# Two sets of row maxima in the first attention of a two-layer block

### What does this kernel compute?

```python
def _L0_attn_ref(x, q_w1, q_b1, q_w2, q_b2, k_w1, k_b1, k_w2, k_b2, v_w1, v_b1, v_w2, v_b2, proj_w, proj_b):
    ...
    q = split_heads(_mlp(x, q_w1, q_b1, q_w2, q_b2))
    k = split_heads(_mlp(x, k_w1, k_b1, k_w2, k_b2))
    v = split_heads(_mlp(x, v_w1, v_b1, v_w2, v_b2))
    attn = jnp.einsum('bhqd,bhkd->bhqk', q, k) * scale
    attn = jax.nn.softmax(attn, axis=-1)
    out = jnp.einsum('bhqk,bhkd->bhqd', attn, v)
    ...
x = L0_attn_x
xn = _layernorm(x, axis=-1)
s = _L0_attn_ref(xn, ...)
g = _silu(_L0_ffn_ref(xn, ...))
x = x + s * g
```

### What was edited?

`mx` gets two sides, one for heads of even number and one for heads of odd number. VectorE's first reduction of head h+2 moves ahead of the negation of head h+1's maxima. TensorE's turn moves from behind score 9 and its weighing to behind score 10 and the maxima's tile that goes with it. The loops of TensorE and VectorE take two heads in a pass, with the side fixed at build time, and head 1 stands ahead of the loop beside head 0.

```diff
@@ -467,7 +467,7 @@
                 with ExitStack() as ctx:
                     va_cur = sb("va_cur", [P, NT, 32], ctx=ctx)
                     pt = sb("pt", [P, NT, 512], ctx=ctx)
-                    mx = sb("mx", [P, NT], ctx=ctx)
+                    mx = sb("mx", [P, 2, NT], ctx=ctx)
                     nm = sb("nm", [NT, 2, P], BF16, ctx=ctx)
                     nm32 = sb("nm32", [NT, P], ctx=ctx)
                     ot_sb = sb("ot_sb", [P, 512], ctx=ctx)
@@ -520,10 +520,10 @@
                                                           start=True, stop=True)
                                 mm.then_inc(sm_ready, 1)
 
-                            def turn_max(h, use):
+                            def turn_max(h, side, use):
                                 pe.wait_ge(maxes_ready, h + 1)
                                 pe.wait_ge(misc_free, use)
-                                nc.tensor.transpose(misc[0:NT, 0:P], mx[:], ident[:]).then_inc(turn_ready, 1)
+                                nc.tensor.transpose(misc[0:NT, 0:P], mx[:, side, :], ident[:]).then_inc(turn_ready, 1)
 
                             def score(h, qc, kt):
                                 pe.wait_ge(st_free, (h * QC + qc) * NT + kt + 1)
@@ -554,7 +554,7 @@
                                                           d32[:, 0:DH0 + 1], start=True, stop=True)
                                 mm.then_inc(nat_ready, 1)
 
-                            def head(h, first, one_on, two_on):
+                            def head(h, side, first, one_on, two_on):
 
                                 for s in range(QC * NT):
                                     score(h, s // NT, s % NT)
@@ -570,8 +570,8 @@
                                         weigh(h, 0, 0)
                                     if s == 9:
                                         weigh(h, 0, 1)
-                                        if one_on:
-                                            turn_max(h + 1, 3 * h + 2)
+                                    if s == 10 and one_on:
+                                        turn_max(h + 1, 1 - side, 3 * h + 2)
                                     if s == 12:
                                         natural(h, 0, 3 * h + 2 + one_on)
                                     if s == 13:
@@ -582,12 +582,14 @@
                             for qt in range(HALF):
                                 score_max(1, qt)
                                 if qt == 0:
-                                    turn_max(0, 1)
-                            head(0, True, 1, 1)
-                            with pe.Fori(1, H - 2) as h:
-                                head(h, False, 1, 1)
-                            head(H - 2, False, 1, 0)
-                            head(H - 1, False, 0, 0)
+                                    turn_max(0, 0, 1)
+                            head(0, 0, True, 1, 1)
+                            head(1, 1, False, 1, 1)
+                            with pe.Fori(1, H // 2 - 1) as two:
+                                for side in range(2):
+                                    head(2 * two + side, side, False, 1, 1)
+                            head(H - 2, 0, False, 1, 0)
+                            head(H - 1, 1, False, 0, 0)
                             weigh(H - 1, 1, 1)
                             natural(H - 1, 1, 3 * H)
 
@@ -619,9 +621,9 @@
                             dve.sem_inc(st_free, 2)
                             dve.sem_inc(misc_free, 1)
 
-                            def row_max(h, qt):
+                            def row_max(h, side, qt):
                                 dve.wait_ge(sm_ready, h * NT + qt + 1)
-                                ins = nc.vector.reduce_max(mx[:, qt:qt + 1], sm[:, qt % 2, :], AX_X)
+                                ins = nc.vector.reduce_max(mx[:, side, qt:qt + 1], sm[:, qt % 2, :], AX_X)
                                 ins.then_inc(sm_free, 1)
 
                             def maxes(h):
@@ -648,39 +650,41 @@
                                                         rec[:].unsqueeze(2).to_broadcast([P, 4, DH0]),
                                                         ALU.mult).then_inc(misc_free, 1)
 
-                            def head(h, first, one_on, two_on):
+                            def head(h, side, first, one_on, two_on):
 
                                 if one_on:
-                                    row_max(h + 1, HALF)
-                                if one_on:
-                                    row_max(h + 1, HALF + 1)
-                                    row_max(h + 1, HALF + 2)
+                                    row_max(h + 1, 1 - side, HALF)
+                                    row_max(h + 1, 1 - side, HALF + 1)
+                                    row_max(h + 1, 1 - side, HALF + 2)
                                 if not first:
                                     normalise(h - 1, 1)
                                 if one_on:
-                                    row_max(h + 1, HALF + 3)
+                                    row_max(h + 1, 1 - side, HALF + 3)
                                     maxes(h + 1)
+                                if two_on:
+                                    row_max(h + 2, side, 0)
                                 if one_on:
                                     negate(h + 1)
                                 if two_on:
-                                    row_max(h + 2, 0)
-                                    row_max(h + 2, 1)
-                                    row_max(h + 2, 2)
+                                    row_max(h + 2, side, 1)
+                                    row_max(h + 2, side, 2)
                                 normalise(h, 0)
                                 if two_on:
-                                    row_max(h + 2, 3)
+                                    row_max(h + 2, side, 3)
 
                             for qt in range(NT):
-                                row_max(0, qt)
+                                row_max(0, 0, qt)
                             maxes(0)
                             negate(0)
                             for qt in range(HALF):
-                                row_max(1, qt)
-                            head(0, True, 1, 1)
-                            with dve.Fori(1, H - 2) as h:
-                                head(h, False, 1, 1)
-                            head(H - 2, False, 1, 0)
-                            head(H - 1, False, 0, 0)
+                                row_max(1, 1, qt)
+                            head(0, 0, True, 1, 1)
+                            head(1, 1, False, 1, 1)
+                            with dve.Fori(1, H // 2 - 1) as two:
+                                for side in range(2):
+                                    head(2 * two + side, side, False, 1, 1)
+                            head(H - 2, 0, False, 1, 0)
+                            head(H - 1, 1, False, 0, 0)
                             normalise(H - 1, 1)
```

### Where does the old version spend its time?

One profiled execution on the slowest core, in us unless ns is written; L12 is line 12 of the kernel. 1 busy time (PEld: TensorE's weight loads), 2 busy tenths in 40 slices (PEclk: granted clock), 3 DMA queues, 4 the chain that ended last, 5 costly groups with the idle time before them and its releaser, 6 DMA issues. The chain is left out here.

```text
span 3201.6 us, 55161 instructions
## 1 busy us (share of the span) xinstructions
PE 2282.7 (71%) x15932; PEld 1173.4 (37%) x15932; DVE 2015.9 (63%) x7925; ACT 1684.3 (53%) x3681; POOL 849.1 (27%) x3207
## 2 busy tenths in 40 slices
PE   2389986966677776776472999679567777777765
PEld 1223334123444443445341233222334444444454
DVE  4156642429888888878321656324498889878881
ACT  2135552222677777877220455422247778778761
POOL 1000000000666554434010000000036655544430
PEclk9758886875688888888786788789557888988878
DMA  2500002012233343432134000111223333334302
GB/s 69 72 7 0 0 0 55 19 60 67 78 92 111 104 116 107 121 108 57 38 104 63 1 0 0 28 27 59 50 70 86 100 106 114 111 106 123 106 11 97
DMA packets 192643, 211.80 MB, mean 66 GB/s; under 512 B 75992, under 2 KB 168296, under 8 KB 191848
## 3 DMA queue, kind: packets, MB, share of 16 engines
q1 hardware_dynamic: 192360, 208.52, 24.5%
HBM read 112.40 MB, written 95.94 MB: 65 GB/s over the span
## 5 line engine op out<-in xcount | busy, mean ns | idle before, releaser
L1469 PE MATMUL pc<-mix,ex 128*128 128x128 f32 (+2 forms) x2560 | 503.1, 340 | 440.5 <-ACT aT L1580 234.4
L1469 PEld LDWEIGHTS pc<-mix,ex 128*128 128x128 f32 (+2 forms) x2560 | 373.1, 216 | 677.3 <-DVE mix L1745 236.4
L624 DVE TENSOR_REDUCE mx<-sm 128x1 f32<-128x1024 f32 x256 | 303.6, 1216 | 283.0 <-PE sm L517 282.9
L602 ACT ACTIVATE pt<-st 128x512 f32<-128x512 f32 x512 | 294.9, 601 | 281.5 <-PE st L532 278.3
L1449 PE MATMUL pb<-dots,kron_pre 128*128 128x116 f32 (+40 forms) x784 | 377.2, 602 | 58.0 <-DMA dots<-dots_dram 57.0
L1543 ACT ACTIVATE junk<-xs,bound 128x212 bf16<-128x212 f32 (+44 forms) x416 | 336.6, 809 | 23.2 <-POOL bound L1347 23.1
L1580 ACT COPY aT<-pc 68x128 f32<-68x128 f32 (+4 forms) x704 | 233.2, 338 | 143.7 <-PE pc L1469 141.6
L517 PE MATMUL sm<-ksp,qsp 72*128 (+1 forms) x512 | 193.1, 467 | 151.7 <-DVEq L618 119.2
L1705 DVE MAX8 seg<-wk 128x8 f32<-128x26 f32 (+61 forms) x1664 | 243.4, 224 | 0.0
L1555 ACT ACTIVATE below<-xs,bound 128x212 bf16<-128x212 f32 (+25 forms) x208 | 168.4, 810 | 131.3 <-POOL bound L1347 110.7
L1668 DVE TENSOR_SCALAR_CACHE_REDUCE wk<-xs,bound 128x212 f32<-128x212 f32 (+25 forms) x208 | 170.2, 856 | 91.6 <-POOL bound L1347 91.3
(11 more groups left out here) (277 smaller groups left out, 3617.1 us busy)
## 6 DMA issues: line engine op xcount, KB each, us to landing
qT_dram<-qT SPq DMA_DIRECT2D x2, 4096.0 KB
qg<-qT_dram SPq DMA_DIRECT2D x64, 128.0 KB, 5.8
at_dram<-ostage SPq DMA_DIRECT2D x32, 256.0 KB, 6.2
mixed_out<-at_dram SPq DMA_DIRECT2D x16, 512.0 KB, 10.6
qsp<-qk_parts SPq DMA_DIRECT2D x36, 128.0 KB
ksp<-qk_parts SPq DMA_DIRECT2D x36, 128.0 KB
dots_dram<-dstage SPq DMA_DIRECT2D x16, 249.0 KB
dots_dram<-dstage SPq DMA_DIRECT2D x16, 241.0 KB
```

The source lines that it names most:

```text
L602: nc.scalar.activation(pt[:, kt, :], st[:, kt % 2, :], ACT.Exp).then_inc(st_free, 1)
L624: ins = nc.vector.reduce_max(mx[:, qt:qt + 1], sm[:, qt % 2, :], AX_X)
L1469: mm = nc.tensor.matmul(pc[0:rows, b, m * P:(m + 1) * P], ex[:, p % 2, j, first_of[kb]:first_of[kb] + rows], mix[:, j, :], start=True, sto ...
```

### How long did it take before?

| | |
|---|---|
| time, median of 3 runs | 3213.54 us (3194.78 to 3239.38) |
| profiled execution: time, span | 3203.31 us, 3201.6 us |
| TensorE (PE) busy | 2282.7 us, 71% |
| VectorE (DVE) busy | 2015.9 us, 63% |
| ScalarE (ACT) busy | 1684.3 us, 53% |
| row maxima on VectorE (L624), whole kernel | 256 reductions, 303.6 us busy, 283.0 us idle before them |

### Faster or slower?

Change in run time: -3.3%.

| | before | after |
|---|---|---|
| median of 10 runs | 3215.74 us (3176.59 to 3243.5) | 3099.46 us (3080.87 to 3106.5) |
| ratio, 95% interval | | 0.9667 [0.9627, 0.9708] |
| span of the profiled execution | 3201.6 us | 3105.4 us |

The medians lie 116 us apart.

What follows compares the result with a forecast made beforehand. TensorE was taken to bound the first attention; 0.97 + 0.77 + 0.46 = 2.2 us a head over 28 heads gave at most 62 us. Taking about 1.6 us a head, 45 us in all, it predicted 3168 us, range 3135 to 3210.

Steps and rivals of the forecast that it cites:

- TensorE sets the pace of this stage and stops once in a head for VectorE: First attention: TensorE idles 0.97 us per head awaiting VectorE's reductions; the change frees the buffer sooner and removes this.
- the slow matmuls behind the stop: Behind the stop, eight weighing matmuls take 1.83 us instead of 1.06, next score pair 1.06 instead of 0.60; most should go.
- the clock's term: Slow TensorE work behind the stop in each head: 0.77 us in the weighing matmuls plus 0.46 in the next score pair.
- the other half of a head has no slow stretch: In each first-attention head, the half without the stop was said to have no slow stretch either.
- A discount: Of up to 2.2 us per head, about 1.6 us was taken, 45 us in all instead of at most 62.
- a new wait: At the next head's first score: the negated maxima's two small transfers get some 3 us instead of 6, keeping the rest.
- The rival: Doubled loop body costs engines issue time or instruction loading, over 2 us per head; about 3230 us. Slower by over 2%: 0.06.

### Why was the prediction wrong?

The main cause of the 116 us is the clock. In 14 of the 16 heads of each batch TensorE stopped once, about 1 us, for VectorE's reduction behind the negation, and behind each of these 28 stops of the profiled execution its granted clock fell from 2.4 to 1.2 GHz, for a stretch of 3 to 20 us. With five matmuls of no use, and the wait for their PSUM bank, put into that stop of the kernel before, and nothing else changed, the kernel took 3129.49 us against 3212.75, and the granted clock between 200 and 300 us and between 300 and 400 us went from 0.74 and 0.85 to 0.98 and 1.00. With the change's order kept and a stop of 0.90 us put back, the kernel took 3243.33 us, and the clock was 0.78 and 0.81. The 30 steps from one turn of the maxima to the next, 15 in each batch, took 543.3 us before, 467.3 with the stop filled and 430.8 after the change: 76.0 us are the clock's, 36.5 the stop's with what order and loop may add.

Point by point:

- That TensorE sets the pace of this stage and stops once in a head for VectorE was right. The stop is 0.97 us, and the change removes it. Its share came out larger than forecast, 1.3 us for each of 28 heads (36.5 / 28), with what order and loop may add.
- That the slow matmuls behind the stop come from the stop, and go with it, was right: 1.83 us for the eight weighing matmuls became 1.06, and the next pair of score products went from 1.06 to 0.60. The Trainium skill, "TensorE: Matmul & The Clock Gate", section "A second HAM failure mode: psum-queue depth-cycling", tells of a like case: a kernel that goes round its PSUM banks leaves TensorE idle for short times between groups of matmuls, and the clock swings between its two levels. This trace agrees: the stop is a wait for one of two PSUM buffers, and the clock was 0.74 to 0.85 with it and 0.99 to 1.00 without.
- The step that failed is the size of the clock's term. The forecast put the slow clock at 0.77 + 0.46 = 1.23 us in a head, from two slow rows of one head that lasts 16.95 us, and took this, with the stop, for the most that there was (62 us). That head was among the shortest. Over the 30 steps the mean is 18.1 us (543.3 / 30), and with the stop filled 15.6 us (467.3 / 30): the clock cost 2.5 us in the mean step, twice the 1.23 us of the sum. That the other half of a head has no slow stretch was true of the head that was read, and not of all: from 198.40 to 222.44 us, a step of 24.04 us, the weighing matmuls are slow to its end, and against the 15.5 us of a head with the stop filled the clock cost over 8 us.
- A discount was the second miss. About a quarter of the gain was held back for a new wait, for the transfers of the negated maxima, which were to have about 3 us where they had 6. (The 6 us were read from a row with two scores, of which the next head's first is the second, so they were a little more.) The 3 us came true: after the change a negation ends at 297.67 us (297.39 + 0.28) and the next head's first score starts at 300.88. The wait did not: that score has 0.24 us of idle time before it, noted as ScalarE's, and among the waits of the two stages no row has TensorE waiting for these transfers.
- The rival, a longer issue or code loading in the loop over two heads, did not show. With that loop and the old order the kernel took 3225.47 us against 3212.75, ratio 1.0005 [0.9956, 1.0054].

A number that was at hand would have put the forecast over 2%: the granted clock of the whole stage. It is the third number from the end in these rows of the kernel before, one for each batch (the busy times in them are of the row maxima and their turn alone):

```profile
180.00:447.00 267.00, 4.22 (x15) 1.24 (x15) 137.73 (x117) 0.77 0.00 0
...
1760.00:2030.00 270.00, 4.19 (x15) 1.24 (x15) 146.88 (x125) 0.80 0.00 0
```

If all that time went with the clock, the full clock would save 267 x 0.23 = 61 us and 270 x 0.20 = 54 us, together 115: an estimate. That it comes near the 112.5 us of the change is luck, as it holds nothing for the stop, and the clock's own share measured 76.0. It is too high for the clock, in part because some of that time stayed: the first step from turn to turn is no faster after the change (17.70 us) than before (17.03).

### What carries over to other kernels?

Where TensorE bounds a stage and its granted clock there is below 1.00, a short stop in each pass can cost far more than the stop: here about 1.2 us of stop and 2.5 us of clock in a head. The slow rows of one pass are a poor measure of it, since the slow stretches differ in length: here they gave 34 us (28 x 1.23). The granted clock of the whole stage gave 115, and 76 were measured, so here the two were a low and a high end. If the stop can't be removed, matmuls without use in it may pay: in this kernel five in each head brought 76 of the 112 us, with no change of order or buffers.

### What did the runs show of the hardware?

- The slow stretch outlasts what set it off, and not always by the same time. With the 0.90 us stop put back, the weighing matmuls were at 1.94 us from 296.68 to 314.38, while TensorE's matmuls followed each other with no idle time noted, and the clock was up again at 316.63 (score pair 0.60 us), 22 us after the stop ended. Behind the next stop of the same length it was up again at 324.02, 5.6 us after the stop ended.
- The same stop does not always lower the clock. In the kernel before, all 28 did. With the new buffers and loop and the old order, the stop of 0.97 us that ended at 1971.39 us was followed by weighing matmuls of 1.06 us, and that step took 15.50 us.
- So one kernel, with the same instructions in each, has heads of 16.9, 18.3, 19.5 and 24.0 us. The ten runs of the kernel before lie within 67 us (3176.59 to 3243.5), those after the change within 26 us (3080.87 to 3106.5); that the uneven heads make this difference fits, but no run shows it by itself.
- A busy share of TensorE says little by itself: 93% before and 97% after in the same 100 us, with 411 and 577 matmuls.
